# The eight terms of a convolution quarter: three halving additions on VectorE in place of one strided reduction

## The diff under test

The strided `tensor_reduce` over eight terms is replaced by three `tensor_tensor` additions: the upper half of the 64 products of each row is added onto the lower half in place (32 elements for each of 16 rows, 512 in all), then 16 onto 16 (256 in all), and the last one adds 8 and 8 (128 in all) and writes `qT`. Each addition waits for the one before it by a new semaphore, `sum_step`. The four multiplies stay as they are.

```diff
-        prep_step = sem("prep_step")
+        sum_step, prep_step = sem("sum_step"), sem("prep_step")
...
                 dve.wait_ge(terms_made, C_TERMS + Q + 1)
+                V.tensor_tensor(t[:, :, 0:32], t[:, :, 0:32], t[:, :, 32:64], ALU.add).then_inc(sum_step, 1)
+                dve.wait_ge(sum_step, 2 * Q + 1)
+                V.tensor_tensor(t[:, :, 0:16], t[:, :, 0:16], t[:, :, 16:32], ALU.add).then_inc(sum_step, 1)
+                dve.wait_ge(sum_step, 2 * Q + 2)
+                pair = t[:].rearrange("p (e b) w -> p e b w", e=2)
                 o = qT[par][:, r:NL:HALF]
-                V.tensor_reduce(o[:, :, :, bass.ds(col, HD)], t[:].rearrange("p a (t j) -> p a j t", j=HD), AX_X,
+                V.tensor_tensor(o[:, :, :, bass.ds(col, HD)], pair[:, :, :, 0:HD], pair[:, :, :, HD:2 * HD],
                                 ALU.add).then_inc(out_ready, 1)
```

## The computation

```python
def _L0_xattn_ref(k, v, q, ssm_kernel, D, head_dim):        # k = v = ctx, q = layernorm(x)
    ...                                                       # k_, v_, q_: (B, H, head_dim, L)
    kv = jnp.einsum('bhil,bhjl->bijhl', k_, v_)
    kv_f = jnp.fft.rfft(kv, n=fft_size)
    kernel_f = jnp.fft.rfft(ssm_kernel, n=fft_size)
    y = jnp.fft.irfft(kv_f * kernel_f, n=fft_size)[..., :L]
    out = y + kv * D[None, None, None, :, None]
    out = jnp.einsum('bijhl,bhil->bjhl', out, q_)
    ...
x = x + jnp.tanh(g_xattn[0]) * _L0_xattn_ref(ctx_2048, ctx_2048, _layernorm(x, axis=-1), L0_xattn_ssm_kernel, L0_xattn_D, 8)
x = x + jnp.tanh(g_ffn[0]) * _L0_ffn_ref(_layernorm(x, axis=-1), ...)
```

## The kernel as it stood

| what | value |
|---|---|
| median time of 3 runs | 5315.33 us (5315.0 to 5315.47) |
| profiled execution: time, span | 5315.0 us, 5313.5 us |
| TensorE busy over the span | 4808.2 us (90%) |
| VectorE busy over the span | 3658.7 us (69%) |
| ScalarE busy over the span | 1894.4 us (36%) |
| GpSimd busy over the span | 1342.5 us (25%) |
| GpSimd busy in the second stage | 0 tenths in every slice |

### Profiler output for the unedited kernel

How to read it: one execution, slowest core, us unless ns; L and a number is a source line. 1 busy time by engine, 2 the same in 40 slices (tenths; PEclk the granted TensorE clock), 3 DMA queues, 4 the chain that set the end, 5 groups by cost and what they waited for, 6 DMA issues and landing times.

```text
span 5313.5 us, 83241 instructions
## 1 busy us (share of the span) xinstructions
PE 4808.2 (90%) x28032; PEld 3889.1 (73%) x28032; DVE 3658.7 (69%) x6140; ACT 1894.4 (36%) x3008; POOL 1342.5 (25%) x930
## 2 busy tenths in 40 slices
PE   4888888888888888935999999999999999999997
PEld 3666666666666667734888888888888888888886
DVE  5999999999999999954645545556455455464443
ACT  4333433334334333313333333333333333333321
POOL 2555555555555555610000000000000000000000
PEclk9999999999999999967999999999999999999998
DMA  3223333323323332245435536454355354543432
GB/s 102 61 68 94 88 90 86 92 87 90 87 91 90 87 87 83 70 152 166 115 127 159 147 110 148 143 159 115 127 161 145 113 145 143 159 115 127 127 95 52
DMA packets 416502, 598.01 MB, mean 113 GB/s; under 512 B 24208, under 2 KB 287376, under 8 KB 416336
## 3 DMA queue, kind: packets, MB, share of 16 engines
q1 hardware_dynamic: 385264, 478.27, 32.1%
q0 software_dynamic: 31072, 117.48, 7.4%
HBM read 511.46 MB, written 84.22 MB: 112 GB/s over the span
## 4 chain that ended last, share of the span: by engine, by line
PE 53%; DMA 1%; DVE 1%; ACT 0%; issue 0%; POOL 0%; DVEq 0%; SPq 0%; POOLq 0%; ACTq 0%
PE h_ps L1208 26%; PE o_ps L1217 26%; PE xt_ps L1194 1%; DMA out_dram<-x1t,put_row 0%; DMA br_all<-in_L_ffn_b_r_dram 0%; DMA wall<-w_col 0%; DVE x1t L1096 0%; DMA x1t<-x,get_row 0%; DVE junk L1023 0%; DVE rst L1010 0%; ACT hf L979 0%; DMA w_row<-wall 0%; DVE rst L1011 0%; ACT x1t L952 0%; ACT hh L982 0%
## 5 line engine op out<-in xcount | busy, mean ns | idle before, releaser
L692 PE MATMUL y_ps<-kvh,toep 128*128 128x288 f16 x9216 | 1808.3, 292 | 279.4 <-DVE prod L516 264.9
L692 PE MATMUL y_ps<-kvl,toep 128*128 128x288 f16 x4608 | 1345.9, 292 | 0.0
L692 PEld LDWEIGHTS y_ps<-kvh,toep 128*128 128x128 f16 x9216 | 919.6, 100 | 576.5 <-DVE prod L516 321.6
L522 DVE TENSOR_REDUCE qT<-prod 128x1024 f32 (+1 forms) x512 | 1035.3, 2022 | 74.3 <-DVE prod L516 9.3
L1208 PE MATMUL h_ps<-xTh,w1h 128*128 128x512 f32 x2048 | 799.3, 390 | 1.6 <-DVE xTl L1101 1.6
L1217 PE MATMUL o_ps<-w2h,hh 128*128 128x512 f32 x2048 | 800.5, 391 | 0.0
L1208 PE MATMUL h_ps<-xTh,w1l 128*128 128x512 f32 x2048 | 797.5, 389 | 0.0
L1217 PE MATMUL o_ps<-w2h,hl 128*128 128x512 f32 x2048 | 797.3, 389 | 0.0
L1208 PE MATMUL h_ps<-xTl,w1h 128*128 128x512 f32 x2048 | 797.2, 389 | 0.0
L1217 PE MATMUL o_ps<-w2l,hh 128*128 128x512 f32 x2048 | 797.0, 389 | 0.0
L1154 DVE TENSOR_TENSOR acc<-acc,o_ps 128x512 f32<-128x512 f32 x512 | 345.9, 685 | 566.5 <-PE o_ps L1217 566.5
(11 more groups left out here) (134 smaller groups left out, 4933.6 us busy)
## 6 DMA issues: line engine op xcount, KB each, us to landing
w1r<-in_L_ffn_W_dram SPq DMA_DIRECT2D x257, 512.0 KB, 7.1
w2r<-in_L_ffn_W_dram SPq DMA_DIRECT2D x257, 512.0 KB, 6.0
toep<-kpad SPq DMA_DIRECT2D x256, 256.0 KB, 4.0
x_row<-in_x_dram SPq DMA_DIRECT2D x66, 512.0 KB, 3.3
c_row<-in_ctx_dram SPq DMA_DIRECT2D x65, 512.0 KB, 5.1
f_row<-in_x_dram SPq DMA_DIRECT2D x65, 512.0 KB, 5.3
out_dram<-x1t POOLq DMA_DIRECT2D x16, 2048.0 KB, 8.1
x<-f_row SPq DMA_DIRECT2D x60, 512.0 KB, 4.4
```

Of the source, the lines that this page charges most:

```text
L522: V.tensor_reduce(o[:, :, :, bass.ds(col, HD)], t[:].rearrange("p a (t j) -> p a j t", j=HD), AX_X, ALU.add).then_inc(out_ready, 1)
L692: ins = T.matmul(y_ps[:, at % YB, :, 0:PAIRS], toep[k][:, tp, d], kvp[k][:, mt], start=(mt == 0 and q == 0), stop=(mt == lt and q == 2))
```

## Expected

VectorE was taken to bound the convolution, busy 1119.31 of 1200 us. Waiting of 5.8 us per head less 1.45 saved, over 128 heads, made about 550 us more: likeliest 5860 us, range 5240 to 6080.

## Measured

Change in run time: +6.0%.

The kernel with the change takes 5634.33 us (median of four runs, 5628.32 to 5643.21) against 5315.4 us: the ratio is 1.0601, 95% interval 1.0582 to 1.0619. It is slower by 319 us. The profiled execution took 5643.21 us with a span of 5641.3 us, 328 us more than the span before.

What follows compares the result with a forecast made beforehand.

Steps and rivals of the forecast that it cites:

- VectorE sets the pace: In the convolution stage VectorE is busiest, 1119.31 of 1200 us, so whatever an addition costs or waits moves the end.
- The saving without waits: Per quarter of the convolution, three additions and their dependences take 1.66 us instead of 2.02: 185 us less over 512.
- the price of a dependence between two VectorE instructions: Each of two new dependences between the additions costs about 0.147 us, the idle time before the reduction.
- The waiting: Per head, four long GpSimd operations each hold VectorE by 1.3 us and two short ones by 0.3: 5.8 us.
- The assumption: An addition with both operands in SBUF can't run while a GpSimd operation is reading; whichever came first finishes.

## Looking back

### Why the prediction was right, and where its sizes were off

The main cause is shown: the additions read both operands from SBUF, and here such an instruction waits until a GpSimd operation that reads SBUF, and began before it, has ended. At 693, 425 and 293 ns without a wait they would take 722 us in all 512 quarters (four for each of the 128 heads, the pieces of the convolution); with the change they take 1235 us, so 512 us are waiting, all of it in the 529 additions that began while a GpSimd operation was under way. With GpSimd writing constants and hardly reading, the waits disappear (longest additions 737, 457 and 295 ns) and the same change takes 5104 us, 0.961 of the kernel before, while the kernel before with that GpSimd keeps its time (0.999). That it is the reading, and not the kind of GpSimd operation, was not separated. The forecast of 5860 us, slower by 545, had the direction and the mechanism; the measured 319 us came out of terms that were each off: too small a saving and too much waiting both made the forecast too long, and idle time that the sum left out made up for part of that.

**VectorE sets the pace: held.** Halving GpSimd's time under the old reduction moved the total by 0.1%; the time that the change adds to VectorE, waits included, is nearly all that the kernel lost (302 of 328 us, below). The loss lies in the convolution, whose last VectorE instruction ends at 2630 us in place of 2301.

**The saving without waits, forecast at 185 us, is 276 us.** The lengths were close (1367 ns estimated for the three additions, 1411 measured). The step that failed is the price of a dependence between two VectorE instructions: it was read off the 0.147 us idle before the reduction, and each of two new dependences was charged with it. Idle time before the first and second addition is 0.034 us (17.7 and 17.5 us over 512), and only the last one shows 0.150 us. That one writes to a column computed in a register, as the reduction did; the gap goes with that instruction, not with the dependence. That the address is its cause was not tested. A quarter thus needs 1.48 us against 2.02.

**The waiting, forecast at 5.8 us per head, is 4.0 us (512 us over 128).** The forecast let each of four long GpSimd operations per head hold VectorE by 1.3 us, covered only by the multiplies, and each of two short ones by 0.3. With the change 361 of the 512 long operations hold an addition, by 1.38 us on average (497 us), 151 hold none, and the 256 short ones together hold for 16 us, 0.06 each. What covers the 151 is above all the small steps between the quarters: 146 of them overlap such a step. A product of 1.96 us that started at 1195.42, for instance, fell on the statistics of a row, which run from 1195.53 to 1197.15 with one operand each, and held up nothing. These steps take some 3 us per head (184.9 us from 600 to 1800 us, 242 quarters) and were left out of the estimate.

**What else was missing from the sum.** VectorE's idle time before the first multiply of a quarter rose from 16.0 to 81.5 us. 30.7 us of it stand behind the last addition, 0.55 us at a time and at most once in eight quarters, which is once per pass of the loop (two heads):

```profile
1206.95 0.29 DVE L527 TENSOR_TENSOR qT<-prod 128x128 f32 x1
1207.82 0.69 DVE L510 TENSOR_TENSOR prod<-y_ps,qx 128x512 f32<-128x512 f32 x1 [0.58 <-DVE qT L527]
```

VectorE's own records show the loop's branch at 1207.06 us, while the addition still runs, and operations on registers until 1207.78. From 600 to 1800 us this wait comes to 17.3 us here; it does not appear in the kernel before, whose pass ends on a reduction of 2.02 us, and comes to 0.4 us in the kernel with the first addition alone and a reduction of the remaining four terms (5472 us), whose pass ends on a reduction of 1.04 us. So the loop's end had been hidden behind a long instruction. Another 47.5 us, against 14, are waits for TensorE, which had itself been kept waiting by VectorE (501 us before its matmuls of the convolution against 265). Its granted clock in the stretch, a mean of times at 2.4 and at 1.2 GHz, was 0.93 against 0.97, with more idle time in between. How much of those waits the clock alone makes stays open.

Together: 512 us of waiting, less 276, and 66 of new idle time give 302 of the 328 us between the two profiled spans; the other 26 lie in smaller groups and overlaps that were not traced.

**The assumption: held.** The forecast assumed that an addition cannot run while a GpSimd operation is reading, and that whichever came first finishes. No row of the kernel before showed it; the runs do, with the numbers above. The Trainium skill, "SBUF — State Buffer", section "Who interferes with whom", says that a VectorE instruction with two SBUF inputs contends with a GpSimd instruction that reads SBUF, and not with one that only writes it. This case agrees on both halves: 1063 ns on average for the first addition beside reading operations, at most 737 ns where GpSimd mostly writes. The Trainium skill, same page and section, also says that the reduction never contends on this chip. This case agrees: the longest of the strided reductions takes 2071 ns with GpSimd reading and 2068 ns with it writing.

### What to carry to other kernels

Before a VectorE instruction is replaced, count its operands in SBUF and look at what GpSimd does in the same stretch: two SBUF operands beside a GpSimd that reads half of the time cost here nearly twice what the cheaper instruction saved. The signature is a group whose mean lies far above its median, with the excess inside the instruction's length and not in the idle column. Price such a wait by what VectorE does while GpSimd runs: here only the additions with two SBUF operands stood still, while the multiplies, with one operand in PSUM, and the small steps between the quarters went on and covered it.

### What the runs showed that had not been expected

The strided reduction is slow for its elements: 2.02 us over 1024 elements that are 8 apart and 1.04 us over 512, about 2 ns each, while the maximum over 1024 neighbouring elements of a row takes 1.21 us. That the distance is the cause was not tested. The three additions, which touch 896 result elements in all, need 1.41 us when nothing holds them up.

GpSimd and VectorE take turns: where several GpSimd operations follow each other, a waiting addition gets in after the one in flight, and the next GpSimd operation then waits for it (672 ns on average in place of 477 for the short product). A held addition ends 0.55, 0.28 or 0.15 us (medians of the three) after the GpSimd operation that held it, some 0.14 us less than the 0.69, 0.43 and 0.29 us that it takes by itself.
